# Layer norm's affine moved from the experts' weights to their tokens, and the routing of two mixtures-of-experts moved within the stages ahead of them

**Trace summary.** The page is one execution under the profiler, slowest core; times in us unless marked ns, Lnnn a source line. Parts: engine busy times, 40 slices in busy tenths (PEclk is TensorE's granted clock), DMA queues, the critical chain, the costliest instruction groups (busy, mean ns, idle before and its releaser), DMA issues. The chain is left out here.

```text
span 1891.8 us, 33133 instructions
## 1 busy us (share of the span) xinstructions
PE 1474.6 (78%) x10240; PEld 1340.3 (71%) x10240; DVE 984.5 (52%) x2689; ACT 773.7 (41%) x2090; POOL 539.5 (29%) x681
## 2 busy tenths in 40 slices
PE   3799989999948999188998898884469467369880
PEld 2799989999938999146997787883268233368880
DVE  6555557884434345266555553332832775554561
ACT  4211134442447666073443435652621342444440
POOL 2300047772143554400000210333210000436644
PEclk8899999999868999588999898996779779579995
DMA  6100001112014433100000000431000000024432
GB/s 211 45 1 1 6 14 27 27 27 108 12 52 159 118 103 87 45 1 1 1 0 1 16 11 23 154 82 42 1 1 0 0 1 0 30 73 119 120 97 83
DMA packets 99852, 89.87 MB, mean 48 GB/s; under 512 B 12120, under 2 KB 92004, under 8 KB 98288
## 3 DMA queue, kind: packets, MB, share of 16 engines
q1 hardware_dynamic: 88176, 64.28, 11.2%
q0 software_dynamic: 11520, 23.62, 4.3%
HBM read 46.43 MB, written 36.70 MB: 44 GB/s over the span
## 5 line engine op out<-in xcount | busy, mean ns | idle before, releaser
L1271 POOL DMA_INDIRECT slots<-U,m_slot_at x180 | 175.3, 974 | 430.5 <-DVE m_slot_at L1177 182.6
L991 PE MATMUL m_pre<-m_xg,m_own 128*128 128x128 f32 x1888 | 260.7, 283 | 19.9 <-ACT m_h L1087 6.8
L991 PEld LDWEIGHTS m_pre<-m_xg,m_own 128*128 128x128 f32 x1888 | 238.9, 198 | 25.4 <-issue 22.6
L1087 ACT ACTIVATE m_h<-m_pre,m_own 128x128 f32<-128x128 f32 x572 | 164.4, 378 | 62.1 <-PE m_pre L991 55.4
L1526 PE MATMUL at_mixed<-at_v,at_probs 128*128 128x130 f32 x1296 | 179.4, 278 | 0.0
L1526 PEld LDWEIGHTS at_mixed<-at_v,at_probs 128*128 128x128 f32 x1296 | 175.4, 194 | 4.8
L1573 ACT ACTIVATE at_probs<-at_scores 128x384 f32<-128x384 f32 x216 | 105.3, 491 | 163.1 <-PE at_scores L1542 162.5
L1003 PE MATMUL m_out<-out_a,m_h 128*128 x1116 | 162.2, 283 | 11.2 <-DVE m_h L1227 9.2
L1003 PEld LDWEIGHTS m_out<-out_a,m_h 128*128 128x128 f32 x1116 | 143.1, 196 | 17.1 <-issue 16.0
L1586 DVE TENSOR_REDUCE at_peaks<-at_sampled 128x1 f32<-128x512 f32 (+1 forms) x180 | 113.6, 636 | 72.4 <-PE at_sampled L1509 72.0
L1280 POOL DMA_INDIRECT U<-results,m_slot_at x108 | 104.3, 966 | 132.3 <-DMA results<-m_y 68.5
(11 more groups left out here) (349 smaller groups left out, 3438.4 us busy)
## 6 DMA issues: line engine op xcount, KB each, us to landing
m_x_in<-slots SPq DMA_DIRECT2D x62, 256.0 KB
results<-m_y SPq DMA_DIRECT2D x62, 256.0 KB
slots<-zeros SPq DMA_DIRECT2D x3, 2048.0 KB, 13.1
l_queries<-l_parts SPq DMA_DIRECT2D x256, 18.0 KB, 1.9
slots<-U,m_slot_at POOLq DMA_INDIRECT x180
X<-in_x SPq DMA_DIRECT2D x1, 2304.0 KB, 9.9
out<-X SPq DMA_DIRECT2D x1, 2304.0 KB, 7.0
in_a<-in_w SPq DMA_DIRECT2D x1, 2064.0 KB, 7.6
```

The source lines that it names most:

```text
L991: last = pe.matmul(pre[n % 2][:, c * 128:(c + 1) * 128], own[n % RING][:, c * 128:(c + 1) * 128], xg[n % RING][:, :], start=True, stop=True)
L1087: last = act.activation(h[n % HELD][:, c * 128:(c + 1) * 128], pre[n % 2][:, c * 128:(c + 1) * 128], act_func, bias=own[n % RING][:, HID + ...
L1271: pool.indirect_dma_start(slots[b], bass.IndirectOffsetOnAxis(ap=slot_at[b][k][:, n:n + 1], axis=0), tokens[b][:, n, :], None).then_inc(la ...
```

**Timings so far.**

- median of 3 runs: 1898.85 us (1897.43 to 1901.28)
- the profiled execution's own time: 1893.62 us
- span of its trace: 1891.8 us
- mean granted TensorE clock: 0.884 of full speed
- TensorE matmul busy: 1474.6 us (78%)
- VectorE busy: 984.5 us (52%)
- ScalarE busy: 773.7 us (41%)
- GpSimd busy: 539.5 us (29%)
- output convolution: 448 to 543 us
- first mixture: 545 to about 800 us
- attention over whole images: 874 to 1155 us
- middle mixture: from 1156 us

**Reference program.**

```python
# pair 0: group norm, 3x3 conv to q, k, v, 7x7 neighbourhood attention, then out_w:
y = conv3x3(attended, out_w, out_b)                      # added to x
# pair 0's experts (8 experts, 2 of them per token)
xn = layernorm(layernorm(x)) * ln_g + ln_b               # _layernorm of the block, and its own with g and b
gate = softmax(xn @ gate_w)                              # top 2 of 8
y = sum_k gate_k * (gelu(xn @ w1[e_k] + b1[e_k]) @ w2[e_k] + b2[e_k])
# pair 1: attention over all 2304 tokens of an image, one head of 16 for q and k, 128 for v
y = softmax(q @ k.T) @ v
# pair 1's experts: 1 of 8 per token, gelu(x @ W1 + b1) @ W2 + b2
# pair 3's experts: 2 of 8 per token, a gated unit
```

**Patch.**

1. `fold` is gone on TensorE, ScalarE and VectorE. Gain and offset are applied where ScalarE copies the turned tokens from PSUM to `xg`, once for each expert tile of the first mixture.
2. In the attention over images the router uses the bank `turned` (of the peaks' and the result's transposes), TensorE waits at each group's end until that bank has been read, and the samples alternate between two banks in all 12 groups.
3. `Lead` gives a function of (part, tile) for the judging and separate times for ranking and sending. In the attention, part 0 is judged at two tiles for each of groups 6 to 8, and of part 1 four tiles of six in groups 10 and 11; before, only part 0 was judged there. Its sends begin in group 9, one for every two steps, as before.
4. In the output convolution the planned length grows to 76.4 us, so that all 24 sends of part 0 are planned inside the stage. The first of them waits for the last third of tile 6; the others follow without a wait.
5. The third mixture's weights get tensors of their own, in the room of the first mixture's.

```diff
-        following, loads = follow(Lead(2, 11.6, 5.8, 2, END, 0, 1.3, fold_at=27.0), x_ready)
+        OC, STEPS = 6.2, 3
+        def judge_at(b, t):
+            n = b * NT // 3 + t
+            return OC * (n + 2) - 0.1 if n < NT * 2 // 3 - 1 else OC * (n + 2) + 0.2
+        def send_paced(engine, move):
+            if move == 0:
+                engine.wait_ge(out_step, STEPS * 7)
+        following, loads = follow(Lead(judge_at, 2, (OC * 7 - 0.2, OC * 11 - 0.2), 2, END, 0, OC * 7 + 1.0, 1.3), x_ready, send_paced)
...
+                        if k % (len(out_of) // STEPS) == 0:
+                            last.then_inc(out_step, 1)
...
-        def fold():
-            yield fold_at
-            pe.wait_ge(*weights_loaded)
-            for e in range(E):
-                for c in range(4):
-                    last = pe.matmul(out[0][:, e * 4 + c:e * 4 + c + 1], w_in[:, e * OWN + c * 128:e * OWN + (c + 1) * 128], P("ln_b"),
-                                     start=True, stop=True)
-            last.then_inc(folded, 1)
...
-                    act.activation(xg[(n + 2) % RING][:, :], x_turned[n % 2][:, 0:128], ACT.Copy).then_inc(xg_ready, 1)
+                    if second:
+                        act.activation(xg[(n + 2) % RING][:, :], x_turned[n % 2][:, 0:128], ACT.Identity, bias=P("ln_b"), scale=P("ln_g")).then_inc(xg_ready, 1)
+                    else:
+                        act.activation(xg[(n + 2) % RING][:, :], x_turned[n % 2][:, 0:128], ACT.Copy).then_inc(xg_ready, 1)
...
-            for e in range(E):
-                act.activation(w_in[:, e * OWN:e * OWN + HID], w_in[:, e * OWN:e * OWN + HID], ACT.Copy, scale=P("ln_g")).then_inc(w_scaled, 1)
...
-        PERIOD, STEP = 25.0, 1.33
+        PERIOD, STEP = 22.5, 1.25
...
-        def bank_of(u, piece, alone):
-            return sampled[1 if alone else (u + piece) % 2]
+        def judge_at(b, t):
+            g = GROUPS + b * 4 + t // 2
+            return planned(g, 9 + t % 2 * 3) - 0.1 if g < GS else END + 1.0 + t % 2
...
+        def bank_taken(engine, g):
+            if GROUPS <= g < GROUPS + 3:
+                engine.wait_ge(following.rows_copied, 2 * (g - GROUPS) + 2)
+            elif g == GROUPS + 3:
+                engine.wait_ge(following.slots_ready[0], 1)
+            elif g > GROUPS + 3:
+                engine.wait_ge(following.rows_copied, TP + 2 * (g - GROUPS - 4) + 2)
...
         def send_paced(engine, move):
-            engine.wait_ge(scored, (GROUPS + 2) * KC + 2 * move - 2)
-        following = follow(Lead(1, PERIOD * GROUPS + 12, 4.0, 1, END, 10, 2 * STEP), x_ready, send_paced)
-        following.banks([sampled[0], sampled[0]], [])
+            engine.wait_ge(scored, SENDS + 2 * move - 4)
+        following = follow(Lead(judge_at, 2, (planned(9, 9) - 0.1, END + 9.0), 1, END, 4, planned(9, 12), 2 * STEP), x_ready, send_paced)
+        following.banks([turned, turned], [])
...
-                    pe.wait_ge(sampled_used, number + (2 if alone else 1))
+                    pe.wait_ge(sampled_used, number + 1)
...
                     weigh(g, b, KC - 1)
+                    if b == 1:
+                        bank_taken(pe, g)
                     if after is not None:
                         turn_peaks(g + 1)
```

More of the change, by code:

```diff
@@ L404, in attention_layer @@
                     "o_turned", "o_stored", "strip_rounded", "strip_split"))
-        out_ready, out_used = map(s.sem, ("out_ready", "out_used"))
+        out_ready, out_used, out_step = map(s.sem, ("out_ready", "out_used", "out_step"))
         images = (Q, K, V)
-        END = 70.0
+        END = 12 * 6.2 + 2.0
         def x_ready(engine, n):
             engine.wait_ge(out_used, n + 1)
-        following, loads = follow(Lead(2, 11.6, 5.8, 2, END, 0, 1.3, fold_at=27.0), x_ready)
+        OC, STEPS = 6.2, 3
[6 more added lines that the diff above has]
+        following, loads = follow(Lead(judge_at, 2, (OC * 7 - 0.2, OC * 11 - 0.2), 2, END, 0, OC * 7 + 1.0, 1.3), x_ready, send_paced)
         following.banks(mixed, turned_o)
@@ L626, in convolutions @@
                     for t in range(NT):
-                        yield 5.8 * t
+                        yield OC * t
                         convolve_out(t)
@@ L752, in additions @@
                     for t in range(NT):
-                        yield 5.8 * t + 5.8
+                        yield OC * t + OC - 0.2
                         dve.wait_ge(out_ready, t + 1)
@@ L797, with __init__ @@
 class Lead:
-    def __init__(self, parts, norm_at, gap, banks, end, sends_from, send_gap, fold_at=None):
-        self.parts, self.norm_at, self.gap, self.banks, self.end = parts, norm_at, gap, banks, end
-        self.sends_from, self.send_gap, self.fold_at = sends_from, send_gap, fold_at
+    def __init__(self, judge_at, parts, rank_at, banks, end, sends_from, send_at, send_gap):
+        self.judge_at, self.parts, self.rank_at, self.banks, self.end = judge_at, parts, rank_at, banks, end
+        self.sends_from, self.send_at, self.send_gap = sends_from, send_at, send_gap
 class Mixture:
-    def __init__(self, allocate, banks, engines, finish):
+    def __init__(self, allocate, banks, engines, finish, rows_copied, slots_ready):
         self.allocate, self.banks, self.engines, self.finish = allocate, banks, engines, finish
+        self.rows_copied, self.slots_ready = rows_copied, slots_ready
 def mixture(nc, P, name, X, room, eps, judge, bias, top, renormalise, w_in, w_out, b2, act_func, weights_loaded, loads, slots, slots_cleared, results,
@@ L836, in mixture @@
     turned_banks = lead.banks if lead else 2
[L837 to L840, removed]
+    from_end = lead.end + 1.0 if lead else 0.0
+    def judge_at(b, t):
+        return lead.judge_at(b, t) if b < led else from_end + 26.0 * (b - led) + t
+    judged_at = [judge_at(b, TP - 1) + 1.0 for b in range(parts)]
+    rank_at = [lead.rank_at[b] if b < led else judged_at[b] + 8.0 for b in range(parts)]
+    sent_at = lead.send_at if lead else judged_at[0] + 11.0
     send_gap = lead.send_gap if lead else 1.3
@@ L843, in mixture @@
     weights_at = [judged_at[b] + (8.5 if lead else 16.0) for b in range(parts)]
-    fold_at = lead.fold_at if lead else expert_at[0] - 12
     MOVES = NP * top
@@ L905, in mixture @@
             "codes_ready", "exp_in", "exp_out", "landed", "mixing", "step"))
-    folded, biased, w_scaled, table_loaded = map(s.sem, ("folded", "biased", "w_scaled", "table_loaded"))
     x_loaded = [s.sem(f"x_loaded{u}") for u in range(XIN)]
@@ L917, in apart_placed @@
     def apart_placed(b):
-        return b < led and turned_banks == 2
+        return 0 <= b < led and turned_banks == 2
     def placed(b):
@@ L950, in part @@
             for t in range(TP):
-                yield norm_at[b] + t * gap[b]
+                yield judge_at(b, t)
                 n = b * TP + t
@@ L961, in part @@
                 last.then_inc(rows_turned, 1)
-            yield judged_at[b] + 8.0
+            yield rank_at[b]
             pe.wait_ge(rows_copied, (b + 1) * TP)
@@ L983, in part @@
                 if 0 <= r < tiles:
-                    if n == 0 and led:
+                    if n == 0 and apart_placed(led - 1):
                         pe.wait_ge(slots_ready[led - 1], top)
@@ L1019, in part @@
                 last.then_inc(back_turned, 1)
-        def fold():
-            yield fold_at
-            pe.wait_ge(*weights_loaded)
-            for e in range(E):
-                for c in range(4):
-                    last = pe.matmul(out[0][:, e * 4 + c:e * 4 + c + 1], w_in[:, e * OWN + c * 128:e * OWN + (c + 1) * 128], P("ln_b"),
-                                     start=True, stop=True)
-            last.then_inc(folded, 1)
-        return Programs(*[part(b) for b in both], *([fold()] if second else []))
+        return Programs(*[part(b) for b in both])
     def scalar_program(act):
@@ L1034, in part @@
             for t in range(TP):
-                yield norm_at[b] + t * gap[b] + 0.5
+                yield judge_at(b, t) + 0.5
                 if b == 0 and t == 0 and not lead:
@@ L1095, in part @@
                     act.activation(y[u % 2][:, a, :], out[(n - 3) % 2][:, 0:C], ACT.Copy).then_inc(y_ready, 1)
-        def fold():
-            yield fold_at + 3
-            act.wait_ge(folded, 1)
-            for e in range(E):
-                act.activation(w_in[:, e * OWN:e * OWN + HID], w_in[:, e * OWN:e * OWN + HID], ACT.Copy, scale=P("ln_g")).then_inc(w_scaled, 1)
-        return Programs(*[part(b) for b in both], *([fold()] if second else []))
+        return Programs(*[part(b) for b in both])
     def vector_program(dve):
@@ L1108, in part @@
             for t in range(TP):
-                yield norm_at[b] + t * gap[b] + 1
+                yield judge_at(b, t) + 1.0
                 dve.wait_ge(rows_copied, b * TP + t + 1)
@@ L1165, in part @@
                 dve.tensor_tensor(behind[b][:, :], peak[b][1][:, :], peak[b][0][:, :], ALU.subtract).then_inc(exp_in[b], 1)
```

(57 more changed lines are left out.)

**Forecast.** TensorE was taken to bound all three places changed; 18 us (attention) + 4 (middle mixture's start) + 13 (convolution) = 35 us less, giving 1864 us, with 1849 to 1877 us in 8 of 10 cases.

**Effect.** Change in run time: -2.3%.

The changed kernel takes 1853.19 us (median of 8 runs, 1852.51 to 1856.35) beside 1897.34 us for the kernel before on the same chips: a ratio of 0.9771, 95% interval 0.976 to 0.9782, or 44 us less. The forecast was 1864 us, within 1849 to 1877. The profiled execution's span is 1850.3 us, 41.5 us less than the 1891.8 of before. The medians differ by 2.6 us more, because the profiled execution of the kernel before lay 3.7 us under its median (1893.62 us) and that of the changed kernel 1.1 us under its own (1852.12 us).

The account below looks back on a forecast made before the run.

Parts of the forecast that it names:

- The attention: Image attention, group 6 to the start of group 11: 118 us instead of 136.3, so 18 us less.
- four groups at 22.3 us: In the attention, each of the four groups judging two tiles takes about 22.3 us with two sample banks.
- Group 9, with the ranking and its wait: Attention group 9 takes 27 to 29 us, as it gets the ranking and a wait for the slots.
- The middle mixture's start: The middle mixture begins with two tiles to judge instead of six: 4 us less.
- The convolution with the first mixture: Output convolution and first mixture's start: folding and late sends go, TensorE starves longer; net 13 us less.
- a longer starving of TensorE beside the sends: Beside the output convolution, all 24 sends starve TensorE again, some 6 us longer.
- The fold: In the output convolution, folding holds TensorE for 9.5 us and leaves it at the low clock; that goes.
- The late sends: Behind the barrier before the first mixture, the last 7 sends hold the experts back; about 9 us of them go.
- The copy with gain and offset: ScalarE's copy in the first mixture costs perhaps 0.1 us more per expert tile, on an engine with slack.

**Why the prediction was right, and where its terms were off.**

The main cause of the 44 us is the second PSUM bank for the attention's samples (the scores that each group of 384 queries computes ahead for the next group's peaks). With the samples alone put back to one bank in groups 6 to 11, the time from group 6 to the start of group 11 was 132.7 us instead of 119.0, and the kernel took 1869.9 us instead of 1853.2. The second cause, nearly as large, is that TensorE no longer folds the layer norm's gain and offset into the experts' weights: with this fold alone put back, the first w1 product came 12.0 us later after the output convolution's start, and the kernel took 1868.9 us. In the traces, which differ by 41.5 us, the bank gives 13.6 us, the fold 12.0, the middle mixture 7.9 and the new places of judging and ranking in the attention 3.6, while the rest of the change beside the convolution costs 1.0. (To judge a tile of tokens is to multiply it by the router; to rank is to give its tokens slots; the sends are GpSimd's indirect DMAs of tokens to their slots.)

The total was right in part by luck: errors of several us in its terms cancelled.

- **The attention, forecast 18 us less, measured 17.3.** The step was to take the length of the undisturbed groups with one bank (23.5 us) and with two (20.9 us) from the old trace, and to add the judging to the better one. It gave 118 us for five groups; they took 119.0. With one bank TensorE's next sample waits until VectorE has reduced the last (690 ns each). Put back to one bank, the 30 samples of groups 6 and 7 started 5.0 us later in sum behind the matmuls in front of them, of 5.1 us that the two groups lost. The wait comes at each of a group's 15 samples, so a mean over clean groups was the right thing to carry over. The sum is nearer than its terms: of the four groups at 22.3 us two took 22.0, but group 8 took 25.1, since TensorE waited 2.6 us for ScalarE, which loaded tables for the router's square root, and group 10 took 23.8.
- **Group 9, with the ranking and its wait, forecast 27 to 29 us, measured 26.2.** The wait for the shared bank at the group's end cost nothing here: the slots were ready at 1074.1 us, and TensorE turned the peaks at 1081.1 without idle time in front. What made the group long was TensorE's wait of 2.3 us for VectorE, whose router work stood in front of the last group's normalisation.
- **The middle mixture's start, forecast 4 us less, measured 3.7, and 4.2 more by its last expert tile.** Its first w1 product comes after two judged tiles, not six. With the early judging of the second part alone taken out, the mixture's last tile came 4.3 us later, counted from the start of the last group, and group 10 was 1.7 us shorter. The term missed that the second part's sends and tiles follow from the judging. The other 3.5 us of the mixture's gain are not settled.
- **The convolution with the first mixture, forecast 13 us less, measured 10.9, but for the wrong reasons.** The sum was 9.5 us for the fold and about 9 for the sends that no longer stand behind the barrier, less some 6 for a longer starving of TensorE beside the sends. The fold was under-sized: it alone is worth 12.0 us from the convolution's start to the first w1 product. Beyond its 9.5 us, the clock fell to 0.50 in its course and stood there until some 5 us behind its end in the kernel before, and it holds back the ranking, on which the sends hang (they began 12.8 us later with it). The late sends were the step that failed. Of the 7 sends behind the barrier only 5 were the first part's; the other two, of the second part, still stand there, at 543.8 and 545.1 us. And moving the 5 inside is worth 1.3 us, not 9: with 19 of 24 sends inside, the first w1 product came 1.3 us later, and the convolution ended 7.0 us earlier.
- **What swallowed the sends' gain.** While GpSimd sends back to back every 1.27 us, TensorE, after some 15 us, issues 15 matmuls in 16.7 us, and ScalarE and VectorE issue nothing. That was forecast for TensorE, from 7 matmuls in 13 us in the old trace. Not forecast was that ScalarE would be caught as well, in front of the 0.5 us copy that VectorE's routing chain for the second part waits for: the copy started at 525 us instead of 504, and TensorE waited 10 us more for the ranking, which stands in its order ahead of the last convolution tile. The old trace had a smaller sign of it: ScalarE idled 4.2 us, to 536.07, with its input ready since 530.3. With gaps between the sends, and nothing else changed, the convolution took 71.6 us instead of 92.5 and the kernel 1848.2 us: 5 us less than the changed kernel by the medians. What is held up in the engines stays open.
- **The copy with gain and offset, forecast 0.1 us for each tile on an engine with slack.** It is 0.18 us (473 ns instead of 292) for each of 93 tiles, and costs nothing that the trace shows: TensorE was busy for 25.0 of 25 us in the middle of that mixture (600 to 625 us), and the expert products took 194.7 us instead of 196.0.
- **The total.** 35 us were forecast and 44 measured, 41.5 of them in the profiled pair. In that pair some 4 us of the difference are the middle mixture's experts and 1.8 the stretch of the first mixture's experts; 3.8 are the last mixture's, whose length scattered between 165.8 and 170.3 us over five other variants with the same code. The convolution gave 2 us less than forecast.

**What to carry to other kernels.**

When a producer and a consumer engine alternate on one PSUM bank inside a loop that is otherwise full, a second bank is worth its wait in every step; the loop's own undisturbed iterations, with and without it, price it in advance. Work that moves under another stage is free only if it leaves the other engines' instruction streams alone: look at what each engine did while the same kind of work ran before, and where a long train of indirect DMAs stood beside a stall, as here, try gaps in it. Where an in-order engine has a small step of a side program in front of its main work, the main work inherits that side program's delays.

**What the runs showed of the hardware.**

Trains of indirect DMAs from GpSimd, issued every 1.27 us, were followed by a stall of TensorE and ScalarE, which had work and no wait that the profile shows. In six kernels with an unbroken train beside the output convolution (before, changed, and four variants) the train began between 490.9 and 509.0 us, and TensorE's first gap came 14.4 to 15.8 us after its first send, wherever that was: 7 matmuls in 13 us in the kernel before, 15 in 16.7 us in the changed one. ScalarE copied a tile that TensorE had finished 14 to 21 us before only 3.2 to 4.0 us after the train's last send had ended, in the changed kernel and in the four variants. In the last mixture of both kernels, too, ScalarE copied a judged tile 10.5 us (before) and 10.7 us (after) after TensorE's products were done, and 3.4 us after such a train. VectorE slowed down in the kernel before (instructions of a chain 0.7 to 1.4 us apart from 524.8 us on, where they were 0.3 apart); in the changed kernel it had a wait for ScalarE. With pauses of 1.4, 1.4 and 6.7 us in the train the stall did not appear. The starts of the few matmuls in the stall lay close to multiples of 0.7 us apart (506.88, 508.30, 509.71, 510.43, 512.54 us).

What is starved was not settled. The Trainium skill, "Runtime: NRT & Kernel Launch", section "Instruction fetch mechanics", says that each engine's sequencer streams its instructions through a DMA queue of its own, in blocks of 16 KiB, at a cost that is mostly hidden. The traces show two instruction queues, with packets of 16 KiB on one and 8 KiB on the other. No run here shows whether that fetch is what the sends hold up: these queues moved no packet from 504 to 526 us in the changed kernel, but two in the kernel before from 509 to 536 us, where TensorE stalled as well.
